# A sign convolution on one core: earlier first addition and left averages, transfers in pieces of four columns, constant taps on another queue

### What does this kernel compute?

```python
# x: (16, 112, 112, 256) float32 in NHWC; kernel: (3, 3, 256, 1)
def _gn(v, G=32, eps=1e-5):           # per image, over H, W and 8 channels
    g = v.reshape(B_, H_, W_, G, C_ // G)
    m = jnp.mean(g, axis=(1, 2, 4), keepdims=True)
    s = jnp.var(g, axis=(1, 2, 4), keepdims=True)
    return ((g - m) / jnp.sqrt(s + eps)).reshape(v.shape)

# ste_sign(x) is +1 where x >= 0 and -1 elsewhere
xq = ste_sign(_gn(x))
kq = ste_sign(kernel)
out = x + depthwise_conv_3x3_same(xq, kq)
```

### What was edited?

Pieces become 14 a side, of four columns (they were 8 of seven), and up to four stores (three) run ahead of the loads. VectorE's first addition of an image comes ahead of its third comparison. The first two batches of averages are begun on the left side's sums alone, for which TensorE needs no more than the left sums and the last image's comparisons, and are completed with the right side's. The three loads of the constant taps are issued by ScalarE, with a semaphore of their own.

```diff
-PIECES = 8
+PIECES = 14
 CW = SW // PIECES
-STORE_LEAD = 3
+STORE_LEAD = 4
...
-            for dh in range(TAPS):
-                rows = taps[H + dh * WORD:H + (dh + 1) * WORD, :, :]
-                src = kern_rows[dh:dh + 1, :].unsqueeze(0).to_broadcast([WORD, PERIOD, TC])
-                sp.dma_start(rows, src).then_inc(taps_loaded, 16)
...
+            act.wait_ge(taps_cleared, 2)
+            for dh in range(TAPS):
+                rows = taps[H + dh * WORD:H + (dh + 1) * WORD, :, :]
+                src = kern_rows[dh:dh + 1, :].unsqueeze(0).to_broadcast([WORD, PERIOD, TC])
+                act.dma_start(rows, src).then_inc(constant_taps_loaded, 16)
...
-            def batch_averages(i, b, after_first):
+            def side_averages(i, b, side):
                 first, end = BATCHES[b]
                 these = slice(first * PAIR, end * PAIR)
-                pe.wait_ge(sums_ready, i * SUMS + GROUPS + PAIR * end)
-
-                if b >= 2:
-                    pe.wait_ge(flags_ready, i * STEPS + BATCHES[b - 2][1])
-                elif after_first:
+                pe.wait_ge(sums_ready, i * SUMS + (GROUPS + PAIR * end if side else GROUPS))
+                average = nc.tensor.matmul(averages[b % 2][:, these],
+                                           averager[:, :].to_broadcast([H, H]),
+                                           sums[:, side, these],
+                                           start=side == 0, stop=side == SIDES - 1)
+                if side == SIDES - 1:
+                    average.then_inc(averages_ready, 1)
+
+            def batch_averages(i, b):
+
+                pe.wait_ge(flags_ready, i * STEPS + BATCHES[b - 2][1])
+                for side in range(SIDES):
+                    side_averages(i, b, side)
+
+            def first_averages(i, after_first):
+
+                if after_first:
                     pe.wait_ge(flags_ready, i * STEPS)
                 for side in range(SIDES):
-                    average = nc.tensor.matmul(averages[b % 2][:, these],
-                                               averager[:, :].to_broadcast([H, H]),
-                                               sums[:, side, these],
-                                               start=side == 0, stop=side == SIDES - 1)
-                average.then_inc(averages_ready, 1)
+                    for b in range(LEAD):
+                        side_averages(i, b, side)
...
             def image(i, after_first=True):
-                for b in range(LEAD):
-                    batch_averages(i, b, after_first)
+                first_averages(i, after_first)
...
                 for s in range(LEAD):
                     flag(i, j, s)
-                for s in range(STEPS):
+                add(i, j, 0)
+                flag(i, j, LEAD)
+                for s in range(1, STEPS):
                     if s + LEAD < STEPS:
                         flag(i, j, s + LEAD)
                     add(i, j, s)
```

More of the change, by code:

```diff
@@ L91, in conv_preact @@
         taps_loaded = sem("taps_loaded")
+        constant_taps_loaded = sem("constant_taps_loaded")
         averager_ready = sem("averager_ready")
@@ L356, in image @@
                         if first == s + LEAD:
-                            batch_averages(i, b, after_first)
+                            batch_averages(i, b)
             image(0, after_first=False)
@@ L366, in _ @@
             nc.vector.memset(taps[:, PERIOD // 2:, :], 0.0).then_inc(taps_cleared, 1)
-            dve.wait_ge(taps_loaded, 16 * (PERIOD + 2 + TAPS))
+            dve.wait_ge(taps_loaded, 16 * (PERIOD + 2))
+            dve.wait_ge(constant_taps_loaded, 16 * TAPS)
             nc.vector.tensor_scalar(taps[:, :, :], taps[:, :, :], 0.0, 4.0,
```

### What did one profiled run look like?

The page is one execution under the profiler, slowest core; times in us unless marked ns, Lnnn a source line. Parts: engine busy times, 40 slices in busy tenths (PEclk is TensorE's granted clock), DMA queues, the critical chain, the costliest instruction groups (busy, mean ns, idle before and its releaser), DMA issues.

```text
span 1456.9 us, 57506 instructions
## 1 busy us (share of the span) xinstructions
PE 950.5 (65%) x25216; PEld 916.1 (63%) x25216; DVE 1064.6 (73%) x1033; ACT 589.2 (40%) x2081; POOL 694.3 (48%) x549
## 2 busy tenths in 40 slices
PE   0274766678576776767667587675857767576673
PEld 0274765667576765766667587674747656576663
DVE  3296895869779595885959679595867949578593
ACT  0861544534145442424544244454414544233400
POOL 2762555525455452555526255462535535255460
PEclk9998897968879797986979778698977979788796
DMA  7929789696997969699697988969699796978745
GB/s 204 419 94 378 311 316 379 234 367 261 384 345 274 373 237 363 278 371 379 213 367 270 355 331 320 379 227 391 256 361 352 271 383 216 384 246 292 242 154 202
DMA packets 70204, 443.65 MB, mean 305 GB/s; under 512 B 8344, under 2 KB 8344, under 8 KB 69960
## 3 DMA queue, kind: packets, MB, share of 16 engines
q1 hardware_dynamic: 69960, 439.93, 81.4%
HBM read 234.37 MB, written 205.52 MB: 302 GB/s over the span
## 4 chain that ended last, share of the span: by engine, by line
DMA 42%; PE 23%; DVE 17%; issue 12%; ACT 3%; SPq 2%; DVEq 0%; ACTq 0%
DMA out_dram<-slots 31%; PE conv L325 18%; DMA slots<-x_dram 11%; DVE flags L401 9%; DVE slots L410 8%; PE averages L313 5%; ACT slots L274 3%; SPq L144 1%; SPq L175 1%; SPq L149 0%; DVE bands L366 0%; DVEq L407 0%; DVEq L60 0%; SPq L181 0%; DVEq L396 0%
## 5 line engine op out<-in xcount | busy, mean ns | idle before, releaser
L325 PE MATMUL conv<-flags,bands 124*128 124x56 fp8e4 (+1 forms) x24576 | 869.9, 199 | 304.9 <-issue 207.4
L325 PEld LDWEIGHTS conv<-flags,bands 124*128 124x128 fp8e4 x24576 | 838.8, 104 | 337.7 <-issue 335.3
L250 POOL TENSOR_TENSOR bands<-pattern,word_mask 124x672 int32<-124x672 int32 x528 | 686.6, 1338 | 726.9 <-PE conv L325 696.4
L274 ACT ACTIVATE slots<-slots 112x448 f32<-112x448 f32 x1024 | 573.5, 563 | 672.1 <-DMA slots<-x_dram 661.0
L401 DVE TENSOR_TENSOR flags<-slots,averages 112x912 fp8e4<-112x912 f32 x512 | 560.8, 1097 | 257.4 <-PE averages L313 257.2
L410 DVE TENSOR_TENSOR slots<-slots,conv 112x896 f32<-112x896 f32 x512 | 552.7, 1080 | 88.9 <-PE conv L325 86.2
L313 PE MATMUL averages<-sums,averager 112*112 112x2 f32 (+2 forms) x640 | 117.7, 288 | 178.4 <-ACT slots L274 168.9
L313 PEld LDWEIGHTS averages<-sums,averager 112*112 112x112 f32 x640 | 107.5, 244 | 179.8 <-issue 176.3
L274 ACT ACTIVATION_READ_ACCUMULATOR slots<-slots 112x1 f32 x1024 | 192.4, 188 | 0.0
L285 ACT COPY slots<-slots 112x256 f32<-112x256 f32 x16 | 6.5, 405 | 116.3 <-DMA slots<-x_dram 116.2
L369 DVE TENSOR_SCALAR bands<-bands 124x6144 f32<-124x6144 f32 x1 | 3.4, 3359 | 22.7 <-DMA bands<-kern_dram 22.7
(11 more groups left out here) (15 smaller groups left out, 2.3 us busy)
## 6 DMA issues: line engine op xcount, KB each, us to landing
slots<-x_dram SPq DMA_DIRECT2D x240, 896.0 KB, 10.5
out_dram<-slots SPq DMA_DIRECT2D x256, 784.0 KB, 11.5
slots<-x_dram SPq DMA_DIRECT2D x16, 784.0 KB, 11.5
bands<-kern_dram SPq DMA_DIRECT2D x6, 126.0 KB
bands<-kern_dram SPq DMA_DIRECT2D x3, 96.0 KB
bands<-kern_dram SPq DMA_DIRECT2D x2, 84.0 KB
bands<-kern_dram SPq DMA_DIRECT2D x2, 42.0 KB
```

What stands on the lines that cost most here:

```text
L250: nc.gpsimd.tensor_tensor(dst, src, msk, ALU.mult).then_inc(bands_ready, 1)
L274: nc.scalar.activation(here, here, ACT.Copy, accum_out=sums[:, side, g:g + 1]).then_inc(sums_ready, 1)
L325: product = nc.tensor.matmul(sums_to[:, lo:hi], bands[:, at:at + FULL], moving[:, lo + off:hi + off], start=dw == 1, stop=dw == 2)
```

### How fast was the old version?

| what | value |
| --- | --- |
| time, median of 3 runs | 1461.83 us (1459.7 to 1467.74) |
| the profiled execution: time, span | 1458.88 us, 1456.9 us |
| VectorE busy | 1064.6 us, 73% |
| TensorE busy | 950.5 us, 65% (mean granted clock 0.835) |
| ScalarE, GpSimd busy | 589.2 us, 694.3 us |
| data queue's packets, share of 16 DMA engines | 81.4% |
| chain that ended last | DMA 42%, TensorE 23%, VectorE 17%, issue 12% |

### What happened to the run time?

Change in run time: -3.2%.

The kernel takes 1419.95 us (median of four, 1404.72 to 1426.38) against 1460.76 us (median of four of the kernel before): a ratio of 0.9681, 95% interval 0.9593 to 0.9769, so it is faster by about 41 us. The slowest run after, 1426.38 us, counts as slow and is left out of the ratio (means of 1414.9 and 1461.5 us); the 41 us are the difference of the medians. The profiled execution of after is that slowest run, with a span of 1424.3 us against 1456.9 us; its readings understate the gain a little.

A forecast was written before the change was run, and what follows sets the result against it. It took a two-stage loop as the bound: 40 us of stores and loads with DMA engines full, then sums through 16 left steps. Gains 7 + 2 + 1 + 5 - 7 = 8 us gave 1453 us, 1436 to 1472 in 8 cases of 10.

The forecast's parts named there:

- A smaller piece may also shorten TensorE's pauses ..., which I don't count in full.: TensorE's pauses without a visible cause, such as 1.90 us, may shrink with smaller pieces; no term in the sum.
- Pieces seen as a matter of the transfers (5 us gained, 7 lost): Loads begin after 8 stored columns, not 14, gaining 0.3 us an image, 5 us; about 46,000 more packets cost 7 us.
- the 5 ns a packet behind the 7 us: Data transfers: about 46,000 added packets at 5 ns each over 16 engines, half on the path, cost 7 us.
- the engines are full and have no bubble to close: Data transfers: four-column pieces move the same bytes through DMA engines already full, leaving no bubble to close.
- Averages taken early (0.45 us an image, 7 us): First averages after the sums: half of TensorE's 0.91 us done before the right half lands, saving 0.45 us an image, 7 us.
- Constant taps on the other queue (1 us): Kernel start: taking the constant taps off the sync queue frees 1 us of issue.
- The addition ahead of the third comparison (2 us): Start of an image: the addition fills a VectorE wait, which is slack after a slow TensorE start; given 2 us.
- The strongest way to the other side: Data transfers: a packet costs 20 ns whatever its length, making the 7 us 29 and the time 1476 us; no separate chance given.

### Why was the prediction wrong?

The direction was right, the size was not: 8 us were forecast, 41 measured. **The main cause of the outcome is the pieces of four columns, and not through the transfers' own time.** With the pieces alone (14 of four columns, four stores ahead of the loads) the kernel took 1430.36 us against 1465.37 us, ratio 0.9765. TensorE's instructions come in 16 KB blocks over a DMA queue of their own, which the page counts against the same 16 engines as the data: 210 blocks, and 178 where a sixth of TensorE's convolution instructions was left out. Of the 110 longer pauses (over 0.5 us) before convolution instructions in the kernel before, 105 end 1.2 to 1.7 us after such a block has landed. With 7 KB data packets a block came every 6.97 us during the right steps, with 4 KB packets every 6.45, with 2 KB packets every 5.69. Before, a block came too late in the first four steps of the left side, just after the landing of an image's right half; TensorE paused there (2.05 us an image; 0.22 with smaller pieces), and its clock spent 15.3 of the 20 us after a landing at the lower level (10.7 with smaller pieces). A step of 48 matmuls costs 2.40 us there and 1.48 at the upper level. So the left steps went from 43.7 to 41.6 us an image; VectorE's waits in them, nearly all for the averages that TensorE makes between its steps, fell from 8.8 to 6.7 us. Over 16 images that makes 34 of the 35 us that the pieces gained.

The Trainium skill, page "Runtime: NRT & Kernel Launch", section "Instruction fetch mechanics", says that an engine streams its instructions in blocks of 16 KiB over its own DMA queue, and that the cost of crossing a block is mostly hidden. The trace agrees on the blocks (210 packets of 16 KB on the instruction queue) and not on the cost: TensorE's waits for nothing that the profile shows make 207.4 us before (76.5 in the left steps, 130.9 in the right) and 98.5 us with pieces of two columns. The Trainium skill, page "DMA: Bandwidth & Descriptors", section "Queues, rings and completion order", says that a DMA engine changes between queues only after a whole packet, which there is several descriptors. Such a packet need not be the profile's of 7, 4 or 2 KB; if it shrinks with the pieces, a block gets in sooner. The series over three sizes agrees in direction, and no run here shows the engine's choice itself.

Point by point:

- **"A smaller piece may also shorten TensorE's pauses ..., which I don't count in full."** This is the step that failed. The sum put it at nothing, without a reason, and it was the largest: about 2.1 us an image for left steps of 43.7, 34 us in all. The wait of 1.90 us for "issue" stood in the chain, and the clock after that landing (0.61 of full from 659.16 to 675.16 us) could be read in the same trace; I took the slow start of TensorE as given.
- **The pauses did not shrink as a sum.** Inside the left steps all pauses of over 0.5 us made 5.5 us an image before and 5.4 with the pieces alone; they moved from the first four steps to later ones, where the clock is more often at its upper level. Up to the fifth addition the left steps got 2.9 us shorter (19.25 to 16.34), after it 0.8 us longer (24.47 to 25.25). From a landing to the last left addition the time at the low clock fell by 4.1 us an image (19.2 to 15.1). At one step in about 2.97 us while low (convolution and averages) and one in 2.01 us when VectorE sets the pace, 4.1 us of low clock are worth about 4.1 x (1 - 2.01 / 2.97) = 1.3 us, an estimate; that the rest of the 2.1 comes from the pauses' new place is not shown. Nor is it shown how much of the low clock the pauses cause, since it lasts 16 us after some landings without any.
- **Pieces seen as a matter of the transfers (5 us gained, 7 lost).** Both terms came to nothing: the turn, from the last left addition to the landing of the next right half, took 40.70 us before and 40.72 with pieces of four columns alone. No run shows the 5 ns a packet behind the 7 us: data packets took 307 ns at 7 KB and 175 ns at 4 KB on the mean, 44 ns a KB in both. That the engines are full and have no bubble to close was right. Only with 2 KB packets did the turn grow, to 42.69 us; whether by the packets or by SyncE's issuing, which made 34% of the chain there and 2% before, is not shown.
- **Averages taken early (0.45 us an image, 7 us).** Right in size: from the landing to the first comparison the time went from 2.37 to 1.92 us in every kernel that has them. No run has this part alone, so what it is worth in the kernel's time is not shown.
- **Constant taps on the other queue (1 us).** Mis-sized. I counted the issue time alone. The whole change but the pieces let the first left half land 5.46 us sooner (36.21 instead of 41.67 us), because the constant taps no longer stand ahead of its pieces at some 100 GB/s. Pieces of four columns alone give 1.4 us of it back (43.05 us); the whole change has 37.45 us.
- **The addition ahead of the third comparison (2 us).** Not seen. In images without an early pause at the low clock, such as the tenth, the second addition ended 11.90 us after the landing before and 11.45 us in the kernel with all but the pieces, which is the earlier front and no more. No run undid this part alone.
- **The strongest way to the other side** (20 ns a packet, 1476 us) did not come about: the turn with 61,000 data packets of 7 KB and with 107,000 of 4 KB is the same.

The rival theory, that the new order at the beginning of an image made the left steps shorter, fell: with everything but the pieces they took 43.31 us, against 43.72 before. With all but the pieces the whole kernel took 1447.70 us; the two ratios make 0.9765 x 0.9878 = 0.965, within the interval of the whole change.

What stays open is how much of the pieces' effect is the packets' length and how much the bytes issued ahead. With 4 KB packets and eight stores ahead, blocks stayed quick in the right steps and the pauses after a landing came back in part (1.19 us against 0.20 with four stores ahead; 1443.33 us); with 7 KB packets and two stores ahead the pauses fell to 0.87 us and blocks came every 6.27 us, but with a queue that ran dry (1498.09 us). With the same 1792 KB of stores ahead, packets of 2 KB instead of 4 brought the left steps from 41.60 to 39.18 us. Both count, and the runs do not say in what shares. TensorE's longer wait for a landing helps too: with a third of the right steps' matmuls left out of the old kernel, the wait grew from 5.9 to 13.0 us, the early pauses fell to 0.73 us and the left steps to 42.42 us.

### What carries over to other kernels?

Where an engine runs thousands of short instructions beside a full DMA queue, read its pauses for "issue" together with the instruction queue's packets: the instructions are one more customer of the DMA engines, and here the size of the data pieces changed how long TensorE waited for them, though the data's own time stayed the same. Ask where a pause falls, and not only how long the pauses are in sum: here the left steps got 2.1 us shorter while the pauses in them made the same sum, moved out of the first steps after a landing, in which the clock was at its lower level. Size a start-up transfer by what moves behind it in its queue, not by the time to issue it.

### What was not expected of the hardware?

Halving the data packets again, to 2 KB, still shortened the left steps (39.18 us) and the right steps (31.13 us), while the same bytes took the turn 2.0 us longer (42.69 against 40.70 us) at a data-queue share of 88.9% instead of 81.4%; the two nearly cancel, and 1424.90 us is not far from the 1430.36 us of 4 KB packets. Three small transfers of constant taps, 96 KB each, held the rate of the whole queue near 100 GB/s for some 10 us at a DMA share of 0.65 to 1.10, where large loads later move 420 GB/s; with the three on another queue the same 10 us brought 2.9 MB instead of 1.0. On that queue they show as 96 packets of 3 KB and 12 of 4 bytes, four small ones a transfer, where a load of x ends with 16; that they ran on four of the 16 engines is likely from this, but not shown.
